# Last scores ahead of the middle group's products, and the residual added in two fp32r parts

## The edit

The scores of the last pair come ahead of the second half of group 1's products; the products of group 2 come right behind, and the turn of group 1 after them. GpSimd splits `hidb` into a rounded part `hbh` and a rest `hbl`, both fp32r, and TensorE adds them with two one-pass products for each token tile, tile 0 before and tile 1 behind the turn of group 2. The transposes `oTA` follow, and the first projection is made for one token tile ahead of the transposes `oTD` and for the other behind them. In group 2 the order of heads is by three instead of by two.

```diff
+        hbh, hbl = sb("hbh", [P, TT, D], F32R), sb("hbl", [P, TT, D], F32R)
...
             gp.tensor_tensor(hidb[:], hid[:], owt[:, O_BO:O_BO + D].unsqueeze(1).to_broadcast([P, TT, D]),
                              ALU.add).then_inc(hidb_ready, 1)
+            pool.wait_ge(hidb_ready, 1)
+            gp.tensor_copy(hbh[:], hidb[:]).then_inc(hidb_ready, 1)
+            pool.wait_ge(hidb_ready, 2)
+            gp.tensor_tensor(hbl[:], hidb[:], hbh[:].bitcast(F32), ALU.subtract).then_inc(hidb_ready, 1)
...
             def weigh_last():
-                for pair in (((0, 0), (1, 0), (0, 1), (1, 1)), ((2, 0), (2, 1), (3, 0), (3, 1))):
-                    for j, t in pair:
+                for j, t in ((0, 0), (1, 0), (2, 0), (0, 1), (1, 1), (2, 1), (3, 0), (3, 1)):
...
                 if T == STEPS - 2:
                     turn(0)
-                    weigh(WEIGH_AT[T - 1], 1)
                 s = T - LAG_SCORES
                 if 0 <= s < PAIRS:
                     scores(s)
+                if T == STEPS - 2:
+                    weigh(WEIGH_AT[T - 1], 1)
...
-            def project_out(c, rows):
-                for t in range(TT):
-                    last = mm(outs[t], oT[0:rows, c, t * P:(t + 1) * P], owt[0:rows, O_WO + c * D:O_WO + (c + 1) * D],
-                              start=False, stop=(c == 1))
-                    if c == 1:
-                        filled(last, "out", t)
+            def residual_in(t):
+                mm(outs[t], id_r[:], hbh[:, t, :], start=True, stop=False)
+                mm(outs[t], id_r[:], hbl[:, t, :], start=False, stop=False)
+
+            def project_out(c, rows, t):
+                last = mm(outs[t], oT[0:rows, c, t * P:(t + 1) * P], owt[0:rows, O_WO + c * D:O_WO + (c + 1) * D],
+                          start=False, stop=(c == 1))
+                if c == 1:
+                    filled(last, "out", t)
+
+            weigh_last()
             turn(1)
             outs = [claim("out", t)[:, 0:D] for t in range(TT)]
-            pe.wait_ge(hidb_ready, 1)
-            mm(outs[0], ident, hidb[:, 0, :], start=True, stop=False)
-            weigh_last()
+            pe.wait_ge(hidb_ready, 3)
+            residual_in(0)
+            turn(2)
+            residual_in(1)
             read(pe, "o", 1)
             heads_turned("oTA", 0, P)
-            mm(outs[1], ident, hidb[:, 1, :], start=True, stop=False)
-            turn(2)
             read(pe, "oTA")
-            project_out(0, P)
+            project_out(0, P, 0)
             read(pe, "o", 2)
             heads_turned("oTD", 1, E)
+            project_out(0, P, 1)
             read(pe, "oTD")
             pe.wait_ge(heads_zero, 1)
-            project_out(1, P)
+            for t in range(TT):
+                project_out(1, P, t)
```

More of the change, by code:

```diff
@@ L524, in weigh_last @@
                 claim("pv", 2)
-                for pair in (((0, 0), (1, 0), (0, 1), (1, 1)), ((2, 0), (2, 1), (3, 0), (3, 1))):
-                    for j, t in pair:
[L527 to L533, removed]
+                for j, t in ((0, 0), (1, 0), (2, 0), (0, 1), (1, 1), (2, 1), (3, 0), (3, 1)):
+                    n = 8 + j
+                    if n == HEADS - 1 and t == 0:
+                        pe.wait_ge(last_head_begun, 1)
+                    else:
+                        read(pe, "scores", n // 2, n % 2)
+                    last = mm(ps[32 * j:32 * j + 32, PV_BANK[2], 0:N], V[:, t, n, :], prob[:, n % 8, t, :],
+                              start=(t == 0), stop=(t == TT - 1))
                 filled(last, "pv", 2)
```

## The program it belongs to

```python
h = tokenize(x)                                            # 256 x 192 per image
qkv = layernorm(h) @ w_qkv.T + b_qkv                       # 12 heads of 16
attn = softmax(q * 16**-0.5 @ k.T + 1.0)
h = h + (attn @ v) @ w_out.T + b_out                       # the part that the change touches
h = h + fq(gelu_fq(layernorm(h) @ fq(W1).T + b1) @ fq(W2).T + b2)
```

## Where the time went without the edit

| | us |
|---|---|
| median of 3 runs | 61.45 (61.25 to 61.77) |
| profiled execution, its own time | 61.27 |
| its span, slowest core (of 58.0 to 59.5) | 59.5 |
| TensorE matmul busy | 50.7 (85%) |
| VectorE busy | 42.4 (71%) |
| ScalarE busy | 35.2 (59%) |
| GpSimd busy | 22.6 (38%) |
| TensorE's share of the chain that ended last | 65% |

### Profiler output for the unedited kernel

The page is one execution under the profiler, slowest core; times in us unless marked ns, Lnnn a source line. Parts: engine busy times, 40 slices in busy tenths (PEclk is TensorE's granted clock), DMA queues, the critical chain, the costliest instruction groups (busy, mean ns, idle before and its releaser), DMA issues.

```text
span 59.5 us, 1242 instructions; the slowest of 8 cores (58.0 to 59.5 us)
## 1 busy us (share of the span) xinstructions
PE 50.7 (85%) x420; PEld 35.9 (60%) x422; DVE 42.4 (71%) x128; ACT 35.2 (59%) x91; POOL 22.6 (38%) x35
## 2 busy tenths in 40 slices
PE   0999799998969988989999999999999684999500
PEld 0333389986675348969798768674766523498200
DVE  3406999999946959997898698795615496559750
ACT  5304179318941961779888995945532889399110
POOL 6950069999980000000040915999200000029100
PEclk9999999999965799999999999999999999999985
DMA  0499898999830000000000000000000000000003
GB/s 0 93 345 260 260 281 261 344 351 286 302 132 0 0 6 6 0 0 0 11 0 0 0 0 0 0 0 11 0 0 0 0 0 0 0 0 0 0 24 109
DMA packets 1157, 4.58 MB, mean 77 GB/s; under 512 B 128, under 2 KB 384, under 8 KB 1024
## 3 DMA queue, kind: packets, MB, share of 16 engines
q1 hardware_dynamic: 1152, 4.51, 25.0%
HBM read 4.32 MB, written 0.20 MB: 76 GB/s over the span
## 4 chain that ended last, share of the span: by engine, by line
PE 65%; DVE 12%; DMA 7%; ACT 6%; issue 5%; DVEq 1%
PE ps L354 9%; PE ps L499 7%; DMA early<-in_cst 7%; PE ps L489 6%; PE ps L342 6%; PE ps L457 5%; PE ps L517 4%; PE ps L467 3%; PE ps L415 2%; PE ps L589 2%; ACT gel L787 2%; PE ps L532 2%; DVE qg L1043 2%; PE ps L395 1%; DVE gel L1033 1%
## 5 line engine op out<-in xcount | busy, mean ns | idle before, releaser
L342 PE MATMUL ps<-busy 128*128 128x512 bf16 x31 | 10.8, 505 | 1.5 <-DVE busy L808 1.5
L980 DVE TENSOR_REDUCE shift<-ps 128x2 fp32r<-128x512 f32 x12 | 7.7, 682 | 0.3 <-PE ps L489 0.3
L342 PEld LDWEIGHTS ps<-busy 128*128 128x128 bf16 x33 | 3.9, 122 | 6.5 <-issue 4.0
L766 ACT ACTIVATE prob<-ps 128x512 f32<-128x512 f32 x11 | 6.0, 596 | 2.4 <-PE ps L499 2.2
L314 POOL TENSOR_TENSOR V<-V,qkv 128x192 f32<-128x192 f32 x2 | 1.2, 598 | 14.6 <-ACT V L642 14.6
L354 PEld LDWEIGHTS ps<-xp,pick_row 128*128 128x128 bf16 x126 | 5.5, 98 | 1.4 <-DVE xp L842 1.1
L332 POOL TENSOR_SCALAR gel<-gel,scal 128x256 int8<-128x256 f32 x2 | 2.1, 1052 | 11.1 <-ACT gel L787 11.1
L832 DVE COPY_PREDICATED ps<-upper,ps 128x96 f32<-128x96 int32 (+4 forms) x24 | 6.2, 320 | 0.1
L354 PE MATMUL ps<-xp,pick_row 128*128 128x96 bf16 x126 | 5.7, 206 | 0.3 <-DVE xp L842 0.3
L294 POOL TENSOR_SCALAR pick_row<-low,early 128x512 bf16<-128x512 uint8 x2 | 3.7, 1848 | 4.1 <-DVE low L815 4.1
L489 PE MATMUL ps<-KK,Q 128*128 128x256 f32 x24 | 4.4, 301 | 0.3 <-ACT KK L642 0.3
(11 more groups left out here) (169 smaller groups left out, 117.1 us busy)
## 6 DMA issues: line engine op xcount, KB each, us to landing
ffn<-in_ffn SPq DMA_DIRECT2D x1, 1344.0 KB, 14.5
tok<-in_tok SPq DMA_DIRECT2D x1, 865.0 KB, 8.8
qkv<-in_qkv SPq DMA_DIRECT2D x1, 674.0 KB, 10.6
low<-in_low SPq DMA_DIRECT2D x1, 512.0 KB, 5.5
early<-in_cst SPq DMA_DIRECT2D x1, 432.0 KB, 4.1
owt<-in_owt SPq DMA_DIRECT2D x1, 388.0 KB, 14.9
out<-yb SPq DMA_DIRECT2D x2, 96.0 KB, 1.7
```

The costliest lines, as they stand in the source:

```text
L342: mm(ps[:, bank, :], busy[:, 0:P], busy[:], start=True, stop=True)
L766: ins = nc.scalar.activation(prob[:, n % 8], i, ACT.Exp, scale=DH ** -0.5)
L980: free(v.tensor_reduce(shift[:, s % 2, :, c], i.rearrange("p (t k) -> p t k", t=TT), axis=AX.X, op=ALU.max, negate=True), "rows", s, j)
```

## Expected

The prediction took TensorE to bound the end: +0.26 - 0.22 + 0.43 - 0.40 = +0.07 us, some 0.1 to 0.2 with pipeline boundaries, giving 61.6 us, range 61.2 to 62.05.

## Measured

Change in run time: +1.2%.

The kernel after took 61.96 us (median of 10 runs, 61.69 to 62.23) against 61.45 us before (10 runs, 60.81 to 61.77). The ratio is 1.0117 with a 95% interval of 1.008 to 1.0155. The medians are taken over all runs and the ratio over undisturbed runs alone, which is why 61.96 / 61.45 = 1.008 is not the same number. So the kernel became slower, by about 0.5 to 0.7 us.

What follows compares the result with a forecast made beforehand.

Steps and rivals of the forecast that it cites:

- The premise: From osum's second turn to the last projection, the path runs almost wholly through TensorE; what counts is which TensorE gaps open and close.
- TensorE's turn and residual just cover that copy: Before the last turn: turn one and a residual (0.32 + 0.22 us) just cover ScalarE's osum copy of 0.39 us and its handover.
- The wait for QS: At the last scores, now behind the first turn: TensorE idles until about 41.46 for VectorE to write QS, +0.26 us.
- nothing waited on those exponentials: After the earlier scores: ScalarE's exponentials are freed earlier, but nothing waited on them; no gain was counted.
- The residual parts: At the residual products: two fp32r products per token tile replace one fp32 product, together 0.66 to 0.44 us, -0.22 us.
- GpSimd's two passes: On GpSimd before the weights are rounded: one pass about 1.01 us and one shorter fit its 1.91 us idle.
- The copy's wait: Before the first projection: TensorE waits for the first oT copy, previously hidden, about +0.43 us with the two handovers.
- the split projection: Before the last projection: half the first projection (about 0.40 of 0.79 us) slips behind the second oT copy, -0.40 us.
- The sum: Over the changed stretch: +0.26 - 0.22 + 0.43 - 0.40 = +0.07 us; with new TensorE pipeline boundaries some 0.1 to 0.2 us.
- The route given for a slower kernel: Parts at weight-load rate, 0.19 us each, add 0.3 us; split projection and turn lose 0.2 us: 62.1 us; slower chance 0.11.

## Afterwards

### Why the prediction was wrong

**The main cause.** The change is slower because the transposes of the last heads' output wait in TensorE's program order behind a projection that itself waits for a ScalarE copy. A turn is the pair of transposes that brings the products of one group of four heads back, for VectorE to normalise; the middle group is heads 4 to 7 and the last group heads 8 to 11. Turning the middle group only after the last group's products makes the copy late: the turn starts at 43.85, VectorE's normalising ends at 44.86, the transposes end at 45.36, ScalarE's copy runs from 45.39, and the projection starts at 45.83. VectorE has the last heads ready at 45.46, but their transposes start at 46.26; before the change they followed VectorE within 0.05 us. From the last turn to the second norm it was 2.57 us before and 3.28 after. With these transposes moved ahead of the projection, and nothing else changed, it is 2.65, and the whole stretch, from the end of the last pair's shifted-query products to the second norm's first statistics, goes from 6.82 to 6.20 us (6.36 before the change). With the middle group's turn put early instead, inside the last products, the copy was in time and the part behind the last turn was 2.57 again, though the turn there cost 0.99 us ahead of it. Of the behaviour behind it the trace shows that TensorE's products did not pass the ones that waited. The Trainium skill says as much in "TensorE: Matmul & The Clock Gate", section "Step-by-step: what each phase is for": weight loads may be pulled ahead, but "The MATMULs themselves stay in program order". The trace agrees: with the operand ready at 45.46 the product began at 46.26.

**The premise.** The prediction said that the path runs almost wholly through TensorE, and that what counts is which TensorE gaps open and close. That step failed. The chain of waits names TensorE where TensorE is never idle, but three results show that much of its busy time was filler. Making the residual products shorter by 0.13 us each, in the old order, left the stretch at 6.36 us. Moving a residual product of the new order into TensorE's wait for the copy left it at 6.85 (6.82 without). Taking away its wait for the shifted queries, QS, by putting the middle group's products back ahead of the scores, made it longer by 0.25. The path goes from scores to exponentials, the last products, ScalarE's copy of them, the last turn, VectorE, the second transposes, ScalarE's second copy and the last projection. The last turn starts 0.05 us after ScalarE's copy ends in the kernel before, in the one after and in the old order with the fp32r residual alone, which the chain of waits does not say. The prediction had TensorE's turn and residual just cover that copy; it is the copy that sets the last turn.

**The wait for QS, +0.26 us.** The prediction charged the scores' wait for the shifted queries, QS, as time lost. The wait is there, 0.27 us, but it is not a cost. Counted from the end of the last shifted-query products, the scores start 0.24 us earlier than with the middle group's products ahead of them, the exponentials follow, and the part of the stretch up to the last turn became 0.25 us shorter. The prediction's sentence that nothing waited on those exponentials was wrong: with the products back ahead of the scores, the last products waited for head 10's exponential and took 1.78 us in the chain instead of 1.21. What sets the end of the last products is the exponential of the last head, 11: they end 1.48 us after its start in the kernel before, in the one after, with the fp32r residual alone and with the middle products put back, wherever they begin (0.35, 0.27 and 0.22 us after that start, and 0.30 us ahead of it). That exponential starts 1.77 us into the stretch before and 1.53 after, which is the whole gain. No row names a wait of the last products for head 11; the constant distance is the evidence.

**The residual parts, -0.22 us.** The residual in two fp32r parts was to take 0.22 us less. The size was about right (0.20 instead of 0.33 us for each tile, so 0.26 in all), and its value was nil: with this put alone into the kernel before, the stretch stayed at 6.36 us. GpSimd's two passes cost nothing measurable either, as forecast.

**The copy's wait against the split projection, +0.43 and -0.40 us.** The prediction added TensorE's wait for ScalarE's first copy of the turned heads. This was sized well: 0.45 us from the transposes' end to the projection. Against it stood a gain of 0.40, since half of the first projection comes behind the last heads' transposes and is hidden by the second copy. This is where the sum went wrong. Before the change these transposes followed VectorE within 0.05 us, so the projection ahead of them cost nothing, and there was nothing to win back. After it the half that is left ahead takes 0.59 us in the chain behind its wait, not 0.40, and the last transposes start 0.75 us later relative to the last turn. The split is worth something only in the new order: with the projection whole again the stretch was 7.16 against 6.82, 0.33 us in the chain.

**The sum.** Forecast was +0.07 us, rounded up to 0.1 to 0.2; the stretch grew by 0.47 (-0.25 in front of the last turn, +0.71 behind it, with rounding), and the median of the time by 0.51. The forecast time of 61.6 us lies 0.36 below the 61.96 measured, which is inside the range given; what was forecast as no change was slower by 1.2% with an interval clear of 1. The route given for a slower kernel (weight loads at 0.19 us setting the pace of the parts, and handovers) was not the one that it took: each part took 0.09 to 0.11 us.

### What to carry to other kernels

Where an engine was busy without a break, the chain of waits here kept to it, and so hid the chain that passes from engine to engine. So list, for the last data to arrive, when each operand is ready and when its consumer starts, and look for the consumer that starts late. Before putting work into an in-order queue ahead of the last data's step, ask what that work itself waits for; a product that waited for another engine's copy here held up what stood behind it, ready or not. A wait that an engine gains is no loss where it starts what the next engine needs earlier.

### What was not expected of the hardware

Products whose weights are 32 columns wide, four heads of them side by side, overlap strongly here: sixteen records of 0.38 to 0.40 us each went by in 1.13 us in the kernel before. Cut into two halves by a turn of two 128-column transposes, the same sixteen took 0.84 + 0.99 us beside the turn's own 0.37, so the interruption cost 0.6 us more than its work against the 1.21 of the kernel after; why is not shown.

The fp32r product of the residual, 192 columns, went at 0.09 to 0.11 us in the chain, and two of them at 0.20 against 0.33 for the one fp32 product. The Trainium skill says, in "FP8 and Floating Point Precision", section "TensorE Precision Notes", that a true fp32 product needs four passes through the array. The trace has two records for it and a ratio in time of 3.3 to 1 against one fp32r product (0.33 to 0.10), which is below four; the chain shows what the product held TensorE for, not its passes.
